# Branch turned round, and unread products of the identity in TensorE's pauses up to the first gate product

### What does this kernel compute?

```python
# k = layernorm(x), v = ctx; per channel, over the 128 tokens
ww = u + kt
q = jnp.maximum(pp, ww)
e1 = jnp.exp(pp - q)
e2 = jnp.exp(ww - q)
y_t = (e1 * aa + e2 * vt) / (e1 * bb + e2)
...
x = x + wkv(time_decay, time_first, layernorm(x), ctx)
g = einsum('th,ih->ti', layernorm(x), gate_w) * gate_s
u = einsum('th,ih->ti', layernorm(x), up_w) * up_s
x = x + einsum('ti,hi->th', silu(g) * u, down_w) * down_s
```

### Which lines change?

The branch on the flag tests the opposite, so that the exact path is the body of the If and the other is the Else. A helper `warm(k)` issues k products of the 128x128 identity with itself into the last buffer of `ps_f`, which nobody reads; it is called for 26 products ahead of the branch and for 19 behind it, between the transposes up to `p_T(3)`.

```diff
--- before.py
+++ after.py
@@ -662,6 +662,11 @@
                                                 start=m == 0 and i == 0, stop=m == MC - 1 and i == len(acts) - 1)
                     last.then_inc(s_dn, 1)
 
+            def warm(k):
+
+                for _ in range(k):
+                    nc.tensor.matmul(ps_f[:, RING - 1, 0:P], ident[:, :], ident[:, :], start=True, stop=True)
+
             def count():
                 pe.wait_ge(s_ones, 1)
                 pe.wait_ge(s_wany, 1)
@@ -678,7 +683,8 @@
                 def down(n):
                     down_(n, exact)
 
-                e_T(2); x1_T(0); x1_T(1); p_T(2); e_T(3); n_T(0); n_T(1); p_T(3); e_T(4); x1_T(2); gate(0); gate(1)
+                warm(4); e_T(2); warm(3); x1_T(0); warm(4); x1_T(1); p_T(2); warm(2); e_T(3); warm(4); n_T(0); n_T(1)
+                warm(2); p_T(3); e_T(4); x1_T(2); gate(0); gate(1)
                 up(0); up(1); gate(2); n_T(2); gate(3); up(2); up(3); x1_T(3); down(0); gate(4); e_T(5); down(1)
                 gate(5); up(4); n_T(3); down(2); e_T(6); x1_T(4); down(3); gate(6); up(6); gate(7); up(7); n_T(4)
                 gate(8); gate(9); down(4); x1_T(5); up(8); down(5); up(9); gate(10); up(10); n_T(5); down(6); e_T(7)
@@ -688,15 +694,16 @@
                 gate(21); down(18); gate(22); up(21); up(22); down(19); gate(23); down(20); down(21); down(22)
                 down(23)
 
-            e_T(0); p_T(0); e_T(1); p_T(1); count()
+            pe.wait_ge(s_ident, 1)
+            warm(12); e_T(0); warm(3); p_T(0); warm(2); e_T(1); warm(3); p_T(1); warm(6); count()
             pe.wait_ge(s_wgu, 16)
             pe.wait_ge(s_wd, 16)
             pe.wait_ge(s_flag, 1)
             found = pe.value_load(flag[0:1, 0:1], min_val=0, max_val=2 * P)
-            with pe.If(found > 0):
+            with pe.If(found < 1):
+                rest_of_program(True)
+            with pe.Else():
                 rest_of_program(False)
-            with pe.Else():
-                rest_of_program(True)
             pe.nop()
```

### What does the profiler show before the change?

One profiled execution on the slowest core, in us unless ns is written; L12 is line 12 of the kernel. 1 busy time (PEld: TensorE's weight loads), 2 busy tenths in 40 slices (PEclk: granted clock), 3 DMA queues, 4 the chain that ended last, 5 costly groups with the idle time before them and its releaser, 6 DMA issues.

```text
span 112.9 us, 1463 instructions
## 1 busy us (share of the span) xinstructions
PE 83.7 (74%) x380; PEld 64.9 (57%) x380; DVE 80.9 (72%) x169; ACT 83.7 (74%) x157; POOL 66.5 (59%) x100
## 2 busy tenths in 40 slices
PE   0034700039249999997999989999999999999940
PEld 0022400039139778766688858876877777888810
DVE  1918989409997999997899999999385266515270
ACT  4453999941998989899999989999984763555500
POOL 2025956890683259889559485795898720473600
PEclk9999999999976999999999999999999999999996
DMA  2999999991000000000000005000040000500005
GB/s 71 275 378 397 386 355 377 370 367 62 4 3 0 0 0 9 0 0 0 0 0 0 0 0 186 6 3 0 0 175 14 0 0 0 192 0 0 0 0 186
DMA packets 6458, 10.77 MB, mean 95 GB/s; under 512 B 560, under 2 KB 3632, under 8 KB 6320
## 3 DMA queue, kind: packets, MB, share of 16 engines
q1 hardware_dynamic: 6304, 10.62, 26.3%
q10 hardware_dynamic: 144, 0.03, 0.2%
HBM read 8.55 MB, written 2.10 MB: 94 GB/s over the span
## 4 chain that ended last, share of the span: by engine, by line
PE 35%; ACT 23%; POOL 13%; issue 10%; DMA 8%; DVE 6%; SPq 1%; DVEq 1%; POOLq 0%; ACTq 0%
PE ps_f L645 20%; PE ps_d L660 9%; DMA wgu<-w_gu 8%; POOL hl L294 3%; POOL yk L258 3%; ACT L308 3%; ACT rden L354 3%; ACT ek L336 3%; ACT junk L392 3%; ACT rden L347 2%; POOL xc L264 2%; PE ps_x L627 2%; ACT sil L406 2%; DVE sbe L487 2%; PE ps_a L600 2%
## 5 line engine op out<-in xcount | busy, mean ns | idle before, releaser
L645 PE MATMUL ps_f<-xh,wgu_r 128*128 128x512 f32 x88 | 35.8, 407 | 0.0
L645 PE MATMUL ps_f<-xl,wgu_r 128*128 128x512 f32 x88 | 34.8, 395 | 0.0
L294 POOL TENSOR_TENSOR hl<-h,hh 128x512 fp32r<-128x512 f32 x20 | 25.7, 1293 | 10.5 <-ACT hh L417 10.3
L559 DVE SCALAR_TENSOR_TENSOR h<-ps_f,vec,sil 128x512 f32<-128x512 f32 (+1 forms) x24 | 17.9, 748 | 10.5 <-PE ps_f L645 5.8
L645 PEld LDWEIGHTS ps_f<-xh,wgu_r 128*128 128x128 f32 x88 | 16.5, 188 | 4.9 <-ACT sil L406 0.4
L600 PE MATMUL ps_a<-ident,ek 128*128 128x128 f32 x32 | 7.2, 368 | 15.9 <-ACT ek L336 8.0
L645 PEld LDWEIGHTS ps_f<-xl,wgu_r 128*128 128x128 f32 x88 | 16.6, 188 | 3.4
L660 PE MATMUL ps_d<-hh,wd_r 128*128 128x512 f32 x40 | 16.5, 412 | 0.4 <-POOL hl L294 0.3
L406 ACT ACTIVATE sil<-ps_f,vec 128x512 f32<-128x512 f32 x20 | 13.6, 688 | 3.0 <-PE ps_f L645 2.9
L660 PE MATMUL ps_d<-hl,wd_r 128*128 128x512 f32 x40 | 15.8, 394 | 0.0
L417 ACT ACTIVATE hh<-h 128x512 fp32r<-128x512 f32 x20 | 12.3, 627 | 4.3 <-DVE h L559 4.0
(11 more groups left out here) (72 smaller groups left out, 132.5 us busy)
## 6 DMA issues: line engine op xcount, KB each, us to landing
xt<-x_tok SPq DMA_DIRECT2D x8, 256.0 KB, 10.5
xc<-x_ch SPq DMA_DIRECT2D x4, 512.0 KB, 11.4
out_ch<-xc SPq DMA_DIRECT2D x8, 256.0 KB, 2.5
wgu<-w_gu SPq DMA_DIRECT2D x1, 1408.0 KB, 9.3
vt<-v_tok SPq DMA_DIRECT2D x2, 512.0 KB, 9.2
vc<-v_ch SPq DMA_DIRECT2D x2, 512.0 KB, 9.8
wd<-w_d SPq DMA_DIRECT2D x1, 768.0 KB, 10.6
vec<-vecs ACTq DMA_DIRECT2D x1, 25.0 KB, 2.3
```

The lines of the kernel that those rows point to most:

```text
L294: nc.gpsimd.tensor_tensor(hl[:, m, :], h[:, n % HS, :], hh[:, m, :].bitcast(F32), ALU.subtract).then_inc(s_hl, 1)
L559: nc.vector.scalar_tensor_tensor(h[r, n % HS, :], ps_f[r, slot(n, 1) % RING, :], vec[r, V_US + m:V_US + m + 1], sil[r, n % 2, :], ALU.mult ...
L645: last = nc.tensor.matmul(ps_f[:, i % RING, :], w, a, start=c == 0 and x is xh, stop=c == CC - 1 and x is xl)
```

### How fast was the old version?

| | |
|---|---|
| time, median of 3 | 114.91 us (114.43 to 115.06) |
| time of the profiled execution | 114.74 us |
| its span | 112.9 us |
| TensorE busy | 83.7 us, 74% |
| ScalarE busy | 83.7 us, 74% |
| VectorE busy | 80.9 us, 72% |
| GpSimd busy | 66.5 us, 59% |
| mean granted TensorE clock | 0.977 |

### What was predicted before the run?

Past 45 us the kernel was taken as bound by TensorE, so an earlier first gate product counts. Terms: 114.9 - 3.0 - 0.7 + 0.3, given as 110.9; with later losses 111.2 us, range 109.6 to 113.4.

### Faster or slower?

The kernel now needs 3.7% less time.

The changed kernel takes 110.48 us (median of 4, 110.09 to 111.56) against 114.98 us before (median of 4): ratio 0.963, 95% interval 0.9549 to 0.9711, so 4.5 us less. It lies inside the range that was forecast.

A forecast was written before the change was run, and what follows sets the result against it.

The forecast's parts named there:

- far code: At TensorE's branch: the 7.93 us of "issue" is fetching the far side's code; turning the branch gives up to 3.75 us.
- behind the loads: At TensorE's branch: the code fetch queues after the loads, the data queue being busy at 107.9% in the 20 to 22 us window.
- 3.0 us: From the branch into the first gate product: the part of the 3.75 us counted as gained by turning the branch.
- 3.75 us: First transposes behind the branch: most that turning it can give back, from start at 24.34 to exponentials ready at 20.59.
- those GpSimd pieces: Addition and weighting on GpSimd, read by later transposes: not released by TensorE, so only 3.0 of 3.75 us counted.
- -0.7: Five transpose groups before the first gate: perhaps two on its chain, some 0.5 us quicker each if TensorE stays awake; 0.7 counted.
- +0.3: The 19 added products behind the branch, some 0.25 us each while slow: those ahead of ready transposes cost 0.3 us.
- Some of it is lost later: After the summed gains: engines also nearly full lose part of them, so 111.2 us was forecast instead of 110.9.

### Why was the prediction right in its cause and its range, and where its terms were off?

The first work behind the branch is a group of four transposes, of the exponentials of unit 2; "the first gate product" is the first product of the feed-forward layer.

**The main cause: far code.** The 4.5 us were won mainly because TensorE no longer jumps over a whole program to reach its next instruction. The prediction read TensorE's 7.93 us of "issue" behind the branch as the fetch of the Else side behind the loads, and gave the turned branch the first place. That was right. With the branch turned round alone the kernel took 110.92 us against 114.89, ratio 0.9673 (0.961 to 0.9737); with the branch as before and all the products it took 115.97. With the branch as before, no products, and the skipped side cut to one group of transposes, it took 110.90 us: what costs is that the jump's target is far off. With all the products added, the first of them behind the branch starts 7.48 us after the flag with the old order and 1.15 us after it with the new one. That the wait is a fetch of code rests on the instruction queue of the DMA, q8: a packet of it moves at 21.6 to 21.8 us in the kernel before and in the one with the products and the old branch (at 18.0 to 18.1 with the later loads held back), some 2.6 us ahead of the first instruction behind the branch; with the branch turned alone or the side cut short no packet of q8 moves from the start to 30 us. The Trainium skill, "Runtime: NRT & Kernel Launch", section "Instruction fetch mechanics", says that prefetch is sequential and that a taken branch to a target outside the fetched window waits for a DMA of that page. These traces agree, with the packet at 21.6 us and the first instruction at 24.34 in the kernel before.

**Its size, 3.0 us, was 1.0 too small.** The prediction counted 3.0 of the 3.75 us that the branch held the first transposes, on the ground that the addition and the weighting on GpSimd weren't released by TensorE. The turned branch alone gave 114.89 - 110.92 = 3.97 (3.0 to 4.5 by its interval, so 3.0 stands at the edge), the side cut short 3.99 (3.2 to 4.5). The step that failed is the one that put those GpSimd pieces on the chain. From the first transposes behind the branch to those of the second layernorm it is 8.34 us before, 8.37 with the branch turned alone and 8.36 with the change: the whole stretch moved with its start. GpSimd's weighting for unit 2 did stay where it was (24.08 before, 23.86 after), but it had slack: before, the scan that reads its transposes started at 30.05 although they had started at 26.93, since VectorE was still at the work that the late first transposes had put off. VectorE's next scan, ScalarE's exponentials of unit 4 (30.21 to 26.30) and GpSimd's next weighting (29.73 to 25.81) all moved by 3.9 us. The rows that show it, first of that scan in the kernel before, 26 to 52 us, then of the weighting and the scan in the changed kernel, 14 to 27 us:

```profile
30.05 1.19 DVE L498 TENSOR_TENSOR_SCAN sbp<-decay,ps_b 128x512 f32<-128x512 f32 x1
```

```profile
23.86 1.28 POOL L242 TENSOR_TENSOR vt<-vt,ek 128x512 f32<-128x512 f32 x1
...
26.13 1.19 DVE L498 TENSOR_TENSOR_SCAN sbp<-decay,ps_b 128x512 f32<-128x512 f32 x1
```

**Loads or the fetch itself.** The prediction laid the wait to code fetched "behind the loads". That is a part: with the later loads held back, so that the DMA engines stood at 0.02 and 0.00 of their time in the two us behind the flag, the first product still came 4.55 us after the flag. So of the 7.48 us some 2.9 are the loads' and the rest is there without them (one execution of each).

**The products, -0.7 and +0.3.** The prediction counted 0.7 us for quicker transposes, with two of the five groups just ahead of the first gate product on its chain, and 0.3 us against it for transposes held up by products: 0.4 net. The net measured is 0.7: from the first transpose behind the branch to the first gate product it takes 12.18 us before, 12.20 with the branch turned alone, 11.50 with the change, 11.51 with only the 19 products behind the branch. That the 0.7 was met is partly luck, for it is made up otherwise. All of it lies in the last stretch, from the first of the five groups to the first gate product: 3.84 us before, 3.83 with the branch turned alone, 3.14 with the change. In the kernel before that stretch starts with this row and ends at 36.52, and TensorE isn't idle in it:

```profile
32.68 1.12 PE L627 MATMUL ps_x<-ident,nt 128*128 128x128 f32 x4 [3.71 <-ACT nt L370]
```

So all five groups stood ahead of the gate product with no wait between them, not two. With the change they don't bind any more: the first gate product reads the low part of the activations from VectorE, which is ready at 31.85 us, 0.05 us before it starts:

```profile
31.17 0.68 DVE L545 TENSOR_TENSOR xl<-ps_d,xh 128x512 fp32r<-128x512 f32 x1
```

That is why the 0.3 us isn't seen either: the two products in this stretch take 0.44 us (30.17 to 30.61), but the gate product would have waited for VectorE. Those ahead of the first transpose end 1.48 us before its data come, and the transposes of x for unit 0, which do start later for the products (2.19 us after the first transpose against 0.90 with the branch turned alone), feed work of VectorE that stands behind its scan and its products for the denominator. With the old branch this cost is real: there four slow products stand in front of waiting data and delay it by 1.87 us. In the kernels' times a gain of the products isn't clearly shown. The ratio is 0.9673 (0.961 to 0.9737) with the branch turned alone, 0.963 (0.9549 to 0.9711) with the change, and 0.9558 (0.952 to 0.9596) with only the 19 products behind the branch, the last on another chip; only the first and the last lie apart, and barely.

**"Some of it is lost later".** Nothing was: from the start of gate(0) to the end of the span it is 76.4 us before and after.

**The sum was added up wrongly.** 114.9 - 3.0 - 0.7 + 0.3 is 111.5, not the 110.9 that stood there, so the 111.2 that was forecast lay below its own terms rather than above them. The terms as forecast come to 3.4 us; in the traces they are 3.94 up to the first transpose behind the branch and 0.68 from there to the first gate product, 4.62 together. So both were too small. Added up rightly and with the same allowance for later losses, the terms give 111.8; that the forecast stood nearer to the 110.48 measured is the slip's doing.

### What carries over to other kernels?

Where an engine branches at run time, put the side that will be executed straight behind the branch, and look in the trace at the engine's first instruction behind it: a long idle time released by "issue", with inputs ready, was the fetch of the far side here. It costs least when it falls into a time in which nothing is waiting, and more while loads run. Work added to keep an engine's clock up belongs behind such a stop, in waits whose data come later than the added work ends.

### What did the runs show of the hardware?

- With a branch of TensorE to a target a whole program away (over 264 products and 96 transposes with their weight loads) the next instruction started 4.55 us after the flag was written with the DMA engines idle, and 7.48 us with them busy; falling through, 1.15 us. What the loads added came before the packet of the instruction queue moved: from the flag to the packet it was 2.0 us with idle engines and 4.7 with busy ones, and from the packet to the instruction some 2.6 in both.
- The granted clock alone doesn't tell the pace. With the branch turned alone the window of 24 to 28 us shows 1.00, the same as in the changed kernel, but four transposes took 1.06 to 1.12 us there against 0.60 to 0.66. With the products ahead of the branch alone the same transposes took 1.06 to 1.12 us and the window shows 0.50, the 1.2 GHz level. The windows, first of the branch turned alone, then of the products ahead of it alone (columns as above):

```profile
24.00:28.00 4.00, 2.56 (x11) 1.76 (x9) 3.70 (x14) 3.90 (x13) 3.39 (x10) 1.00 0.36 132
```

```profile
17.00:18.00 1.00, 0.00 (x0) 0.00 (x0) 0.96 (x6) 0.97 (x5) 1.00 (x1) 0.66 1.06 378
...
24.00:28.00 4.00, 2.48 (x11) 1.67 (x9) 3.71 (x14) 3.91 (x13) 3.29 (x10) 0.50 0.33 121
```

  So a 1.00 ahead of the first recorded fall may stand for either level, and the transposes' own time decides. The Trainium skill, "TensorE: Matmul & The Clock Gate", Part 1, says that the throttled state is the default and that activity lifts it; these transposes, slow after an idle stretch although 1.00 is shown, agree.
- Products that keep TensorE busy early didn't carry over a pause. With only the 26 ahead of the branch the four transposes at 12.83 us took 0.63 us, against 1.09 with the branch turned alone; but TensorE idled since 15.6 us, the granted clock fell to 0.66 in the us from 17 and to 0.50 behind it, and the first products of gate(0) still took 0.78 and 0.63 us, against 0.50 and 0.40 with the 19 behind. This is read from one execution of each.
